# Expert rows gathered by an inverse list, alternating edge blocks and a ring of five weight sets in a two-layer graph network

## The chip, the cores and the metric

The kernel runs on one core of one Trainium2 chip. The metric is the time of one execution on the device, in microseconds; shown is the median of the runs.

## What is computed

Two layers over a graph of 625 nodes with 256 features and 20625 edges (two directions and loops). Each layer adds a graph part and a mixing part to x, and then a mixture of experts with two experts per node. Cut to what bears on the change:

```python
# layer 0, experts: 8 of 256 -> 1024 -> 256, two per node
xn = layernorm(x)
y_e = gelu((xn * ln_g[e] + ln_b[e]) @ W1[e] + b1[e]) @ W2[e] + b2[e]
x = x + sum over the node's two experts of weight * y_e
# layer 1, graph part: three aggregates over the edges into each node
bases = layernorm(x) @ W_bases                     # 625 x 128
agg_sym, agg_sum, agg_max = segment_sum / segment_max(bases[src], dst)
# layer 1, mixing part: keys, values, queries (dense), then
# layer 1, experts: 64 of 256 -> 512 -> 256, two per node
h = relu(xn @ W1[e] + b1[e]);  y_e = h @ W2[e] + b2[e]
x = x + sum over the node's two experts of gate * y_e
```

## The kernel before

The 625 nodes lie as 5 tiles of 125 (`NT`, `TP`). Each engine runs its own program in the order in which its code is written; semaphores join them. No planner moves instructions. The stages, with the places that the change touches:

- **Lists and layer 0** (to about 350 us). ScalarE's `zero_rows` writes zeros over the scratch table `xs` (4 MB) and over the rest of `fys`.
- **First dispatch.** A router on TensorE and VectorE gives each node its two experts and, in `rowf`, a row for each of the two copies of it: copies of one expert stand together, in blocks of 128 rows (`blkexp` holds the expert of a block). `put` holds these rows as integers. GpSimd's `dispatch` scatters the normalised rows `xn` to `xs` by ten indirect DMAs, of 125 rows of 1 KB each. ScalarE then loads 128 rows of `xs` per block into one of two `fx`. Meanwhile TensorE and VectorE work out the expert bias (`expert_bias`: the combine weights times b2) and the degrees of the nodes and their prefix sums (products with `ones` and `tri`, results `deg`, `first`, `ends`), which the edge stage needs.
- **Expert blocks.** 14 blocks as a rule (`NFULL`), with two slots for W1 and W2 (1 MB each). T(s) (`turn_block`) turns the rows of a block by TensorE's transposes, VectorE scales them into fxT (`keep_block`), H(s) (`block_hidden`) makes the first product, ScalarE the gelu, R(s) (`block_result`) the second product, VectorE copies it (`keep_y`), ScalarE stores it to `fys`. TensorE's order is H(s), R(s−1), T(s+1). SP loads W1 behind H two blocks ago and then W2 behind R two blocks ago, in one line.
- **Fetch.** GpSimd gathers each node's two results from `fys` by ten indirect DMAs into `ya` and `yb`, and VectorE adds them to x (`add_results`).
- **Edge stage.** 41 blocks of 512 edges, sorted by their end. The messages are `bases[src]` with features on partitions. They come two ways: by products with a one-hot of the source nodes (15 matmuls; VectorE's `one_hot` builds 1024 columns), or by GpSimd's gathers of rows from `btab`, which TensorE transposes. Pairs of blocks take the two ways in turn. VectorE's scan (`running_max`) then forms a running maximum that starts anew where a flag from `new_node` says so; TensorE turns the runs back (`turn_runs`), ScalarE copies them and SP stores them to `rtab`. SP's code for block b: load of the flags for b+3 (a ring of three), then the store of block b, which waits for `run_out`. From block 23 on VectorE also weighs node tiles between scans (`weigh`, operations over 1280 elements).
- **Second dispatch**, as the first, by `put` and ten scatters; rows whose slots overflow go to spare places.
- **Sets of experts.** 32 sets of two experts, 2 MB each, with a ring of three weight sets in SBUF. Sets 0 and 1 are loaded before the edge stage, set 2 when `c_out` has reached 14, the others as a slot comes free: SP loads W1, GpSimd W2. ScalarE loads the rows from `xs` (three slots). T, H, the turn of the hidden rows, and R follow as above, with the bias of the experts made ahead of them.
- **Last fetch** from `ys`, the sum, and the output.

The lines that the steps below name most: L671 the scatters, L1114 and L1120 the degree products, L1076 T, L1088 H, L1099 R, L2061 fxT, L526 and L530 SP's loads of W1 and W2; in the edge stage L1223 the products with the one-hot, L1230 and L1240 the transposes, L2298 the scan, L2126 the one-hots, L550 and L586 SP's flags and stores; in the sets L1324 T, L1335 H, L1358 R, L599 and L722 the reloads of W1 and W2.

Of the kernel before, what the change touches and what calls it, by code (L numbers as in the profile page):

```python
# [55 lines left out]
NDB = -(-NMB // 2)  # L56
PE_DB = [d for d in range(NDB) if d % 2 == 0]
# [39 lines left out]
def gps_kernel(nc, a):  # L97
    with ExitStack() as ctx:
# [116 lines left out]
        put = sb("put", [TP, 2, NT], U32)  # L215
# [40 lines left out]
        arep = late[:, 1024:1792].bitcast(BF16).rearrange("p (s n) -> p s n", s=3)  # L256
        runs = late[:, 1792:2816].rearrange("p (s n) -> p s n", s=2)
        turned_runs = late[:, 2816:3840].rearrange("p (s n) -> p s n", s=2)
        got = late[0:TP, 2816:2816 + NT * DB].rearrange("p (t d) -> p t d", t=NT)
# [18 lines left out]
        zerow = zerob[:, :].bitcast(F32).unsqueeze(1)  # L278
        xe = flat[:, 0:3 * D].rearrange("p (s d) -> p s d", s=3)
# [4 lines left out]
        ew = shared[:, :].rearrange("p (s w e n) -> p s w e n", s=3, w=2, e=2)  # L284
# [13 lines left out]
        xs = nc.dram_tensor("xs", [SPARE + 2 * N, D], F32, kind="Internal")  # L298
# [10 lines left out]
        dchain, achain, pchain = sem("dve_step"), sem("act_step"), sem("pool_step")  # L309
# [15 lines left out]
        arep_loaded = [sem(f"arep_loaded{i}") for i in range(3)]  # L325
        rows_got = [sem("rows_got0"), sem("rows_got1")]
# [25 lines left out]
        fw2_loaded = [sem("fw2_loaded0"), sem("fw2_loaded1")]  # L352
        fy_stored = [sem("fy_stored0"), sem("fy_stored1")]
        xs_zero, put_ready, xs_put = sem("xs_zero"), sem("put_ready"), sem("xs_put")
        xe_loaded = [sem(f"xe_loaded{i}") for i in range(3)]
        ew1_loaded = [sem(f"ew1_loaded{i}") for i in range(3)]
        ew2_loaded = [sem(f"ew2_loaded{i}") for i in range(3)]
        ew2_more = [sem(f"ew2_more{i}") for i in range(3)]
# [90 lines left out]
        def _(sp):  # L449
# [69 lines left out]
            f2v = a["L0_ffn_W2"].rearrange("e (c p) d -> e p c d", p=128)  # L519
            sp.wait_ge(blk_ready, 1)  # L520

            def block_weights(s, c):
# [5 lines left out]
                if c >= 2:  # L528
                    sp.wait_ge(b_y, no(s, c, -1))
                sp.dma_start(fw2[:, c % 2], f2v[bass.ds(e, 1)].rearrange("o p c h -> p (o c) h")  # L530
                             ).then_inc(fw2_loaded[c % 2], 16)
# [10 lines left out]
            def load_sources(i):  # L542
                d = PE_DB[i]
                n = min(2 * MB, E - d * 2 * MB)
                sp.dma_start(srep[:, i % 2, 0:n], row_ap(src_list.ap()[d * 2 * MB:d * 2 * MB + n], TP)
                             ).then_inc(srep_loaded[i % 2], 16)

            def load_flags(b):
                n = edges_in(b)
                sp.dma_start(arep[:, b % 3, 0:n], row_ap(new_node.ap()[b * MB:b * MB + n])  # L550
                             ).then_inc(arep_loaded[b % 3], 16)
# [4 lines left out]
            for b in range(3):  # L556
                load_flags(b)
# [5 lines left out]
            for s in range(2):  # L563
                sp.dma_start(ew[:, s, 0], w1v[s]).then_inc(ew1_loaded[s], 16)
                sp.dma_start(ew[:, s, 1], w2v[s]).then_inc(ew2_loaded[s], 16)
# [3 lines left out]
            with sp.If(slow > 0):  # L569
                for i in range(2):  # L570
                    sp.wait_ge(srep_loaded[i], 16)
                for i in range(3):
                    sp.wait_ge(arep_loaded[i], 16)
                sp.nop()
            with sp.Else():
                for b in range(NMB):
                    i = PE_DB.index(b // 2) if b // 2 in PE_DB and b % 2 == 0 else None
# [1863 lines left out]
```

## Time and profile before

| What | us |
|---|---|
| Median of 3 runs | 1082.61 (1081.18 to 1084.16) |
| The profiled execution, its own time | 1087.43 |
| Span of its trace | 1085.7 |
| Busy: TensorE, VectorE, ScalarE, GpSimd | 731.7, 504.2, 181.0, 336.3 |
| Mean granted clock of TensorE (of 1) | 0.839 |
| DMA: 153.16 MB, mean over the span | 141 GB/s |
| DMA's busy share from 800 to 870 us | 0.16 |

The page cuts the span into 40 slices of 27 us, and says for each how busy every engine was, which clock TensorE was granted and what the DMA engines moved; the timeline gives single instructions with the idle time before them and what ended it; windows give the same for stretches. A busy share of one engine over the whole span says little here, since each stage has another limit.

### The profile page before, as it was taken

What the parts mean: (1) busy time and instruction counts of PE and PEld (TensorE: products, weight loads), DVE (VectorE), ACT (ScalarE), POOL (GpSimd) and SP (SyncE); (2) the same over time, 40 slices, a digit from 0 to 9 for tenths busy, and PEclk for the clock granted to TensorE, in tenths of its full rate; (3) what the DMA queues carried; (4) which work ended last, traced back from release to release, by engine and by line L of the source; (5) the groups of instructions that cost most, each with busy time, mean ns of one, the idle gap of its engine ahead of it and who ended that gap; (6) DMA issues with size and microseconds to landing.
All of it is one profiled execution on the core that took longest, in us unless ns stands there. A gap on an engine that the chain in (4) does not pass through costs nothing.

```text
span 1085.7 us, 11873 instructions
## 1 busy us (share of the span) xinstructions
PE 731.7 (67%) x4099; PEld 529.6 (49%) x4099; DVE 504.2 (46%) x1062; ACT 181.0 (17%) x355; POOL 336.3 (31%) x340
## 2 busy tenths in 40 slices
PE   2467663989987488888318788777332388888770
PEld 2344553868776487777306455433222244444430
DVE  7449999376752611111233356488366422222211
ACT  1112212224221003222100021111100011111110
POOL 3236655577651120000313525363200411111113
PEclk9989876989999559999757989888655589999995
DMA  3420500000000246777641345464220179999952
GB/s 115 109 83 8 191 1 1 1 1 1 2 1 2 72 140 213 261 266 261 176 123 31 84 117 135 119 162 129 82 78 1 48 276 414 411 413 412 413 217 72
DMA packets 102288, 153.16 MB, mean 141 GB/s; under 512 B 12826, under 2 KB 78128, under 8 KB 102221
## 3 DMA queue, kind: packets, MB, share of 16 engines
q1 hardware_dynamic: 67814, 94.18, 26.0%
q0 software_dynamic: 15968, 41.15, 10.8%
q10 hardware_dynamic: 18438, 16.97, 4.7%
q8 instruction: 37, 0.61, 0.2%
q14 instruction: 31, 0.25, 0.1%
HBM read 127.45 MB, written 24.78 MB: 140 GB/s over the span
## 4 chain that ended last, share of the span: by engine, by line
PE 42%; DVE 24%; DMA 17%; issue 4%; POOL 3%; ACT 1%; DVEq 1%; SPq 0%; ACTq 0%; POOLq 0%
DMA big<-xs 10%; PE ps L1223 6%; PE ps L1088 4%; DVE big L1884 4%; PE ps L903 4%; DVE big L1612 4%; PE ps L1099 4%; PE ps L948 3%; DVE ya L1612 3%; PE ps L1335 3%; DMA arena<-in_L_ffn_W_dram 2%; PE ps L790 2%; PE ps L1358 2%; DVE arena L2298 2%; PE ps L889 2%
## 5 line engine op out<-in xcount | busy, mean ns | idle before, releaser
L948 PE MATMUL ps<-big 125*128 125x208 bf16 x825 | 97.6, 280 | 39.4 <-DVE big L1612 30.5
L948 PEld LDWEIGHTS ps<-big 125*128 125x128 bf16 x825 | 83.7, 109 | 57.2 <-DVE big L1612 36.1
L1223 PE MATMUL ps<-arena,early 125*128 125x512 bf16 (+1 forms) x315 | 79.8, 414 | 20.5 <-DVE arena L2298 15.2
L1884 DVE TENSOR_SCALAR big<-iota,srcf 125x640 bf16<-125x640 f16 x165 | 78.8, 533 | 2.0
L2298 DVE TENSOR_TENSOR_SCAN arena<-arena,ps 128x512 f32<-128x512 bf16 (+1 forms) x41 | 51.6, 1258 | 57.6 <-PE ps L1240 29.4
L1612 DVE TENSOR_TENSOR big<-ps,b1cols 128x512 f32<-128x512 f32 x32 | 22.1, 691 | 119.7 <-PE ps L1344 119.7
L722 POOL DMA_DIRECT2D arena<-in_L_ffn_W_dram x29 | 20.5, 706 | 155.0 <-PE ps L1358 155.0
L1088 PE MATMUL ps<-big,arena 128*128 128x128 f32 x448 | 55.9, 285 | 17.9 <-DVE big L2061 11.4
L647 POOL TENSOR_TENSOR arena<-arena,picks 125x400 f32 x28 | 37.2, 1330 | 89.2 <-ACT picks L1439 87.4
L1335 PE MATMUL ps<-arena,big 128*64 128x512 f32 x256 | 64.5, 626 | 0.2 <-DVE big L2385 0.2
L706 POOL DMA_INDIRECT lwo<-btab,srcs x40 | 39.5, 988 | 80.6 <-issue 50.5
L1088 PEld LDWEIGHTS ps<-big,arena 128*128 128x128 f32 x448 | 53.4, 199 | 21.2 <-issue 14.3
L1223 PEld LDWEIGHTS ps<-arena,early 125*128 125x128 bf16 x315 | 32.8, 108 | 61.9 <-issue 18.8
L1358 PE MATMUL ps<-arena,big 128*64 128x256 f32 x512 | 61.7, 384 | 1.3 <-issue 1.3
L671 POOL DMA_INDIRECT xs<-xn,put x20 | 24.1, 1204 | 115.1 <-DVE put L2369 67.1
L1612 DVE TENSOR_TENSOR big<-big 125x624 bf16<-125x624 bf16 (+2 forms) x63 | 58.2, 924 | 0.2
L903 PE MATMUL ps<-arena,xn 125*128 125x250 f32 (+1 forms) x240 | 50.7, 361 | 5.5 <-ACT tmpf L1429 4.2
L1358 PEld LDWEIGHTS ps<-arena,big 128*64 128x64 f32 x512 | 37.5, 139 | 33.9 <-issue 20.5
L740 PE MATMUL ps<-ident,xn 125*128 125x125 f32 x30 | 7.0, 419 | 68.1 <-DVE xn L1656 68.1
L2070 DVE COPY big<-ps 128x256 f32<-128x256 f32 x14 | 5.9, 425 | 100.9 <-PE ps L1099 100.9
L706 POOL DMA_INDIRECT kphi<-btab,srcs x40 | 40.9, 1023 | 37.2 <-PE ps L1230 26.2
L677 POOL DMA_INDIRECT ya<-fys,get x5 | 6.6, 1326 | 143.0 <-issue 143.0
(345 smaller groups left out, 1345.0 us busy)
## 6 DMA issues: line engine op xcount, KB each, us to landing
arena<-in_L_ffn_W_dram SPq DMA_DIRECT2D x63, 1024.0 KB, 9.1
arena<-in_L_ffn_W_dram POOLq DMA_DIRECT2D x29, 1024.0 KB, 11.1
rtab<-arena SPq DMA_DIRECT2D x40, 256.0 KB, 3.0
big<-xs ACTq DMA_DIRECT2D x46, 128.0 KB, 10.8
arena<-new_node SPq DMA_DIRECT2D x40, 128.0 KB, 4.2
xs<-zerob ACTq DMA_DIRECT2D x4, 1024.0 KB, 8.5
ys<-big ACTq DMA_DIRECT2D x32, 128.0 KB, 9.7
arena<-src_list SPq DMA_DIRECT2D x10, 250.0 KB
```

The source lines that it names most:

```text
L647: pool.tensor_tensor(adj5[:, 0:5, :, win], adj5[:, 0:5, :, win], rows_of(g, 0, 5), ALU.add).then_inc(flush_step, 1)
L706: pool.indirect_dma_start(fetched[i % 2][:, j, :], None, btab.ap(), bass.IndirectOffsetOnAxis(ap=srcs[:, 8 * d + j:8 * d + j + 1].bitcast( ...
L903: m = pe.matmul(ps[:, 6, 0:(t1 - t0) * TP], xn[:, s, c * 128:(c + 1) * 128], adj5[:, b, s, t0 * TP:t1 * TP], start=(s == 0), stop=(s == NT ...
L948: m = pe.matmul(psflat[:, at:at + KC * WIN], ohs[:, s, u, t * TP:t * TP + 128], weighted[:, s, u].rearrange("p k n -> p (k n)"), start=fir ...
L1088: m = pe.matmul(ps[:, 2 + 2 * (c % 2) + h, m_ * 128:(m_ + 1) * 128], fw1[:, c % 2, k, (4 * h + m_) * 128:(4 * h + m_ + 1) * 128], fxT[:, c ...
L1099: m = pe.matmul(ps[:, 6 + c % 2, 0:D], fh[:, c % 2, k, :], fw2[:, c % 2, k, :], start=(k == 0), stop=(k == 7))
L1223: m = pe.matmul(ps[:, 6 + b % 2, 0:n], split[:, t, k, :], onehot[:, i % 2, t, (b % 2) * MB:(b % 2) * MB + n], start=(k == 0 and t == 0), s ...
L1335: m = pe.matmul(ps[64 * e:64 * e + 64, 2 + s % 2, :], xeT[:, s % 2, k, 64 * e:64 * e + 64], ew[:, s % 3, 0, e, k * H1:(k + 1) * H1], start ...
L1358: m = pe.matmul(ps[64 * e:64 * e + 64, 6 + s % 2, 0:D], hact[:, s % 2, k, 64 * e:64 * e + 64], ew[:, s % 3, 1, e, k * D:(k + 1) * D], star ...
L1612: return v.tensor_tensor(out, p, q, op)
L1884: return v.tensor_scalar(ohs[:, s, u, :], iota16[0:EP, :], col, None, ALU.is_equal)
L2298: v.tensor_tensor_scan(runs[:, b % 2, 0:n], arep[:, b % 3, 0:n], ps[:, 6 + b % 2, 0:n], runs[:, (b - 1) % 2, MB - 1:MB] if b else -3e38, A ...
```

## The change

- The scatter into `xs` is gone. SP stores `xn` plainly to `xn_rows` (once per layer). VectorE's `place` splits each row number into its block and its place in the block, and builds one-hots of both, the block's one weighted with the node's number; ten matmuls on TensorE sum them to the inverse list `spots` (which node stands at which place). GpSimd gathers each block's 128 rows by `spots` straight into `fx` (layer 1: `xe`, now four slots). ScalarE loads no rows and writes no zeros to `xs`.
- `expert_bias` is cut into `expert_gates`, which stays, and the products with b2, which stand behind the last block or set. The degree products stand behind the blocks too; the prefix takes 5 matmuls in place of 15.
- In the block loop TensorE's order is H(s), T(s+1), R(s−1), VectorE makes fxT ahead of the copy of R, and W2 of all blocks but the first two comes from GpSimd, behind R two blocks ago.
- Edge blocks take the two ways one by one (even by one-hot, odd by gather). The flags have a ring of four, GpSimd counts its gathers by halves, and SP stores a block's runs two blocks later.
- The ring of weight sets in layer 1 has five places; sets 2 to 4 are loaded at the point where set 2 was. GpSimd issues the rows of set s and then W2 of set s.

```diff
-            def dispatch(n):
-                pool.wait_ge(put_ready, n + 1)
-                for k in range(2):
-                    for t in range(NT):
-                        pool.indirect_dma_start(xs.ap(), bass.IndirectOffsetOnAxis(ap=put[:, k, t:t + 1], axis=0),
-                                                xn[:, t, :], None).then_inc(xs_put, 16)
+            def gather_rows(dst, n, col, sem_):
+                pool.indirect_dma_start(dst, None, xn_rows[n].ap(),
+                                        bass.IndirectOffsetOnAxis(ap=spots[:, col:col + 1], axis=0)
+                                        ).then_inc(sem_, 16)
+            def second_weights(b):
+                if b >= 2:
+                    e = pool.value_load(blkexp[0:1, b:b + 1], min_val=0, max_val=E0 - 1)
+                    pool.wait_ge(b_y, b - 1)
+                    pool.dma_start(fw2[:, b % 2], f2v[bass.ds(e, 1)].rearrange("o p c h -> p (o c) h")
+                                   ).then_inc(fw2_more[b % 2], 16)
+            def feed_blocks(b0, b1):
+                for b in range(b0, b1 + 1):
+                    if b < b1:
+                        if b >= 2:
+                            pool.wait_ge(b_xT, b - 1)
+                        gather_rows(fx[:, b % 2, :], 0, b, fx_loaded[b % 2])
+                    if b > b0:
+                        second_weights(b - 1)
...
+            def place(nb, count):          # TensorE
+                pe.wait_ge(spot_ready, count)
+                for i in range(2 * NT):
+                    m = pe.matmul(ps[:, 7, 0:nb], spot_row[:, i, :], spot_col[:, i, 0:nb], start=(i == 0),
+                                  stop=(i == 2 * NT - 1))
...
             def block_step(s, c):
                 block_hidden(s, c)
+                if not is_last(s):
+                    turn_block(ahead(s), c + 1)
                 if c not in (0, NFULL):
                     block_result(back(s), c - 1)
-                if not is_last(s):
-                    turn_block(ahead(s), c + 1)
...
+            def place(nb, count):          # VectorE
+                done(v.tensor_scalar(step128[:, 0:nb], iota_f[0:TP, 0:nb], 128.0, None, ALU.mult))
+                done(tt(cols, each, step128[:, 0:nb].unsqueeze(1).to_broadcast([TP, 2 * NT, nb]), ALU.is_ge))
+                done(v.tensor_reduce(spot_blk, cols, AX.X, ALU.add))
+                done(v.tensor_scalar(spot_blk, spot_blk, -1.0, None, ALU.add))
+                mark(tt(cols, iota_f[...], spot_blk[...], ALU.is_equal))
+                done(v.scalar_tensor_tensor(out=spot_low, in0=spot_blk, scalar=-128.0, in1=spot_f, op0=ALU.mult,
+                                            op1=ALU.add))
+                mark(tt(spot_row, iota_f[...], spot_low[...], ALU.is_equal))      # 10 x 128
+                done(tt(cols, cols, who[...], ALU.mult))
+                v.memset(held[0:1, :], 0.0).then_inc(spot_ready, 1)
+                dve.wait_ge(spot_mm, count)
+                v.tensor_copy(spots[:, 0:nb], ps[:, 7, 0:nb]).then_inc(spots_out, 1)
...
+                for b in range(NMB):       # SP, edge stage
+                    if b % 4 == 0 and b // 4 + 2 < NSET:
+                        sp.wait_ge(onehot_ready, b // 4 + 1)
+                        load_sources(b // 4 + 2)
+                    if b + 4 < NMB:
+                        sp.wait_ge(run_step, b + 1)
+                        load_flags(b + 4)
+                    if b >= 2:
+                        store_runs(b - 2)
...
-            for s in range(3, E1 // 2):
-                sp.wait_ge(s_h, s - 2)
+            for s in range(RING, E1 // 2):
+                sp.wait_ge(s_h, s - RING + 1)
...
+            for s in range(E1 // 2):       # GpSimd, sets
+                if s >= 4:
+                    pool.wait_ge(s_xT, s - 3)
+                gather_rows(xe[s % 4], 1, s, xe_loaded[s % 4])
+                if s < RING:
+                    continue
+                pool.wait_ge(s_y, s - RING + 1)
+                pool.dma_start(ew[s % RING][1], w2v[s]).then_inc(ew2_more[s % RING], 16)
```

The program's rows show the moves at three places. GpSimd before, at the first dispatch and the fetch behind the blocks:

```order
L671 DMA xs<-xn,put 5346x256 x10
L435 TENSOR_LOAD nblocks
L435 ISA x2
L436 COMPARE_AND_BRANCH
L436 UNCONDITIONAL_BRANCH
L438 UNCONDITIONAL_BRANCH
L677 DMA ya<-fys,get 125x256 x5
L677 DMA yb<-fys,get 125x256 x5
```

GpSimd after, from the same place on:

```order
L684 DMA big<-xn_rows,spots 128x256 x4
L699 TENSOR_LOAD blkexp
L699 ISA x2
L701 ISA
L701 DMA arena<-in_L_ffn_W_dram 128x8x256
L684 DMA big<-xn_rows,spots 128x256
L699 TENSOR_LOAD blkexp
```

Between the dispatch and the fetch GpSimd had nothing to do; now it issues a row gather (L684) and W2 (L701) for each block.

TensorE before, from the end of the prefix products (L1120) into the blocks (L1076 is T, L1088 H, L1099 R):

```order
L1120 MATMUL ps<-cnt,ones 125x1 x4
L1120 MATMUL ps<-cnt,tri 125x1
L1122 MATMUL ps<-ones,unsorted 1x1
L1039 MATMUL ps<-zerob 128x1
L1076 MATMUL ps<-ident,big 128x128 x2
L1088 MATMUL ps<-big,arena 128x128 x16
L1039 MATMUL ps<-zerob 128x1
L1076 MATMUL ps<-ident,big 128x128 x2
L1088 MATMUL ps<-big,arena 128x128 x16
L1099 MATMUL ps<-arena,big 128x256 x8
L1039 MATMUL ps<-zerob 128x1
```

TensorE after, at the same place (L1065 is the product for the inverse list, L1127 T, L1139 H, L1153 R):

```order
L1065 MATMUL ps<-arena,kphi 128x17 x10
L1090 MATMUL ps<-zerob 128x1
L1127 MATMUL ps<-ident,big 128x128 x2
L1139 MATMUL ps<-big,arena 128x128 x16
L1090 MATMUL ps<-zerob 128x1
L1127 MATMUL ps<-ident,big 128x128 x2
L1139 MATMUL ps<-big,arena 128x128 x16
L1090 MATMUL ps<-zerob 128x1
L1127 MATMUL ps<-ident,big 128x128 x2
L1153 MATMUL ps<-arena,big 128x256 x8
L1139 MATMUL ps<-big,arena 128x128 x16
```

The bias and degree products are gone from ahead of T(0), ten matmuls for the list stand there, and from the third block on T comes ahead of R.

TensorE in the edge stage before (L1223 the product with the one-hot, L1230 the transposes of gathered rows, L1240 those of the runs):

```order
L1223 MATMUL ps<-arena,early 128x512 x15
L1240 MATMUL ps<-ident,arena 128x128 x4
L1223 MATMUL ps<-arena,early 128x512 x15
L1240 MATMUL ps<-ident,arena 128x128 x4
L1230 MATMUL ps<-ident,lwo 128x128 x4
L1240 MATMUL ps<-ident,arena 128x128 x4
L1230 MATMUL ps<-ident,lwo 128x128 x4
L1240 MATMUL ps<-ident,arena 128x128 x4
```

And after, a little behind the start of the stage (L1283, L1289 and L1299 are the same three):

```order
L1283 MATMUL ps<-arena,early 128x512 x15
L1299 MATMUL ps<-ident,arena 128x128 x4
L1289 MATMUL ps<-ident,lwo 128x128 x4
L1299 MATMUL ps<-ident,arena 128x128 x4
L1283 MATMUL ps<-arena,early 128x512 x15
L1299 MATMUL ps<-ident,arena 128x128 x4
L1289 MATMUL ps<-ident,kphi 128x128 x4
L1299 MATMUL ps<-ident,arena 128x128 x4
```

Two blocks by one-hot no longer follow each other.

## Rows read from the trace of the kernel before

**Rows 1.** Windows: each engine's busy us (instructions), granted clock, DMA share, GB/s.

```profile
403.00:527.00 124.00, 108.10 (x711) 97.54 (x711) 14.99 (x39) 33.30 (x113) 0.00 (x0) 0.98 0.66 230
...
870.00:1054.00 184.00, 155.46 (x960) 80.96 (x960) 48.58 (x96) 30.68 (x64) 20.48 (x29) 0.98 0.95 375
```

**Rows 2.** Timeline, first dispatch: start, us, engine, line, operation, out<-in, idle before.

```profile
373.18 0.16 DVE L2045 CAST put<-rowf 125x5 uint32<-125x5 f32 x1
...
374.42 1.39 POOL L671 DMA_INDIRECT xs<-xn,put  x1 [42.53 <-issue]
...
374.94 1.21 PE L1023 MATMUL ps<-ident,picks 125*8 125x125 f32 x5 [6.47 <-DVE picks L1612]
...
382.33 10.66 PE L1114 MATMUL ps<-ones,arena 125*125 125x1 f32 x50 [0.51 <-DVE x L1612]
...
400.29 0.67 PE L1076 MATMUL ps<-ident,big 128*128 128x128 f32 x2
...
403.01 0.77 PE L1088 MATMUL ps<-big,arena 128*128 128x128 f32 x2 [2.05 <-DVE big L2061]
```

**Rows 3.** Timeline of TensorE, expert blocks.

```profile
419.24 3.81 PE L1088 MATMUL ps<-big,arena 128*128 128x128 f32 x32 [1.09 <-issue]
422.89 3.62 PE L1099 MATMUL ps<-arena,big 128*128 128x256 f32 x16
...
426.43 0.41 PE L1076 MATMUL ps<-ident,big 128*128 128x128 f32 x2
...
516.22 3.84 PE L1088 MATMUL ps<-big,arena 128*128 128x128 f32 x32 [1.14 <-DMA arena<-in_L_ffn_W_dram]
```

**Rows 4.** Groups by line, TensorE, expert blocks: busy us, mean ns, idle before, releasers.

```profile
L1088 PE MATMUL ps<-big,arena 128*128 128x128 f32 x448 | 55.9, 285 | 17.9 <-DVE big L2061 11.4 <-DMA arena<-in_L_ffn_W_dram 4.4 <-issue 2.2
```

**Rows 5.** The page, costliest groups: GpSimd's loads of 1 MB.

```profile
L722 POOL DMA_DIRECT2D arena<-in_L_ffn_W_dram x29 | 20.5, 706 | 155.0 <-PE ps L1358 155.0
```

**Rows 6.** DMA issues, expert blocks: count, KB, median us to landing.

```profile
big<-xs ACTq DMA_DIRECT2D x12, 128.0 KB, 6.2
```

**Rows 7.** Waits of VectorE, 602 to 771 us: total us, times, longest.

```profile
DVE arena L2298 <- PE ps L1240: 29.4, 14, 6.4
DVE arena L2298 <- DMA arena<-new_node: 14.0, 6, 4.1
```

**Rows 8.** Timeline, a stretch of the edge stage with the weighing.

```profile
736.60 6.30 PE L1223 MATMUL ps<-arena,early 125*128 125x512 bf16 x15 [3.13 <-DVE arena L2298]
...
738.25 1.47 DVE L1612 TENSOR_TENSOR arena<-weights,big 125x1280 f32<-125x1280 f32 x1
...
743.18 3.40 PE L1223 MATMUL ps<-arena,early 125*128 125x512 bf16 x15
...
743.57 1.28 DVE L2298 TENSOR_TENSOR_SCAN arena<-arena,ps 128x512 f32<-128x512 bf16 x1 [2.33 <-PE ps L1240]
...
744.77 2.05 DVE L2126 TENSOR_SCALAR arena<-arena,nodeid 125x1024 bf16<-125x1024 f16 x5
...
752.79 2.74 PE L1223 MATMUL ps<-arena,early 125*128 125x512 bf16 x6 [3.13 <-DVE arena L2298]
```

**Rows 9.** Timeline, second dispatch.

```profile
850.65 1.22 POOL L671 DMA_INDIRECT xs<-xn,put  x1 [67.12 <-DVE put L2369]
...
870.17 1.13 PE L1324 MATMUL ps<-ident,big 128*128 128x128 f32 x4 [10.44 <-DMA big<-xs]
```

**Rows 10.** One line's starts; timeline of TensorE; DMA issues, 860 to 1054 us.

```profile
L1335 PE MATMUL ps<-arena,big x256: 592/592/1116, 871.5 to 1047.3; 128*64 128x512 f32 x128
...
897.21 1.94 PE L1335 MATMUL ps<-arena,big 128*64 128x512 f32 x8
...
arena<-in_L_ffn_W_dram POOLq DMA_DIRECT2D x29, 1024.0 KB, 11.1
...
xs<-xn,put POOLq DMA_INDIRECT x4, 3.7
```

**Rows 11.** Timeline, the fetch behind the blocks.

```profile
558.30 2.07 DVE L2110 SCALAR_TENSOR_TENSOR x<-yb,gate,x 125x256 f32<-125x256 f32 x5 [6.44 <-DMA yb<-fys,get]
```

More of the change, by code:

```diff
@@ L55 @@
 NMB = -(-E // MB)
-NDB = -(-NMB // 2)
-PE_DB = [d for d in range(NDB) if d % 2 == 0]
+NSET = -(-NMB // 4)
+NGOT = NMB // 4
 EPS = 1e-5
@@ L283, in gps_kernel @@
         ye = flat[:, 3328:3328 + 3 * D].rearrange("p (s d) -> p s d", s=3)
-        ew = shared[:, :].rearrange("p (s w e n) -> p s w e n", s=3, w=2, e=2)
+        EW_AT = ((0, 2048), (4096, 6144), (8192, 10240), (12288, 14336), (16384, 19584))
+        ew = [[arena[:, at:at + 2048].rearrange("p (e n) -> p e n", e=2) for at in pair] for pair in EW_AT]
+        RING = len(EW_AT)
         lst = sb("lst", [128, KD, 6])
@@ L555, in _ @@
                 load_sources(i)
-            for b in range(3):
+            for b in range(4):
                 load_flags(b)
@@ L570, in _ @@
                 for i in range(2):
-                    sp.wait_ge(srep_loaded[i], 16)
-                for i in range(3):
+                    sp.wait_ge(srep_loaded[i], 32)
+                for i in range(4):
                     sp.wait_ge(arep_loaded[i], 16)
@@ L575, in _, with store_runs @@
             with sp.Else():
-                for b in range(NMB):
-                    i = PE_DB.index(b // 2) if b // 2 in PE_DB and b % 2 == 0 else None
-                    if i is not None and i + 2 < len(PE_DB):
-                        sp.wait_ge(onehot_ready, i + 1)
-                        load_sources(i + 2)
-                    if b + 3 < NMB:
-                        sp.wait_ge(run_step, b + 1)
-                        load_flags(b + 3)
+                def store_runs(b):
                     sp.wait_ge(run_out, b + 1)
@@ L686, in rest @@
             def rest():
+                feed_blocks(NFULL, NBLK)
                 for q in range(2):
@@ L1066, in _ @@
             slots(E0)
-            expert_bias(E0, b2e0)
+            place(NBLK, 1)
             def turn_block(s, c):
@@ L2044, in _ @@
                 mark(v.tensor_copy(get[:, k, :], rowf[:, :, k]))
-                m = v.tensor_copy(put[:, k, :], rowf[:, :, k])
-                if k:
-                    m.then_inc(put_ready, 1)
-                else:
-                    mark(m)
-            expert_bias(E0, sel0)
+            for k in range(2):
+                mark(v.tensor_copy(spot_f[:, k * NT:(k + 1) * NT], rowf[:, :, k]))
+                mark(v.tensor_copy(who[:, k * NT:(k + 1) * NT], nodeid[:, :]))
+            place(NBLK, 1)
+            expert_gates(E0, sel0)
             def expert_of(s, c):
@@ L2128, in one_hot @@
                 m.then_inc(onehot_ready, 1)
+            expert_bias(E0)
             one_hot(0)
             one_hot(1)
+            dve.wait_ge(p_mm, 1)
+            done(v.tensor_copy(deg[:, :], ps[0:TP, 0, 0:NT]))
+            done(v.tensor_scalar(cnt[:, :], deg[:, :], 1.0, None, ALU.subtract))
+            v.tensor_scalar(miss[:, :], cnt[:, :], 0.0, -BIG, ALU.is_equal, ALU.mult).then_inc(p_out, 1)
+            dve.wait_ge(p_mm, 2)
+            mark(v.tensor_copy(first[:, :], ps[0:TP, 0, 0:NT]))
+            mark(v.tensor_copy(loose[:, :], ps[0:1, 1, 0:1]))
+            step.wait()
+            done(tt(nt2[:, :], first[:, :], cnt[:, :], ALU.add))
+            done(v.tensor_scalar(nt2[:, :], nt2[:, :], -1.0, 0.0, ALU.add, ALU.max))
+            v.tensor_copy(ends[:, :], nt2[:, :]).then_inc(p_out, 1)
+            dve.wait_ge(p_out, 2)
             done(add_results(0))
```

264 lines of the change are left out of this document (131 added, 133 removed).

## The prediction

> **What bounds the kernel now.** I read the page's slices first, to cut the span into stages, and then each stage with the view that shows its limit. In the stage of the expert blocks (403 to 527 us) TensorE is busy 108 of 124 us at a granted clock of 0.98, and the DMA engines only 0.66 [rows 1]: TensorE sets the pace, with holes. In the stage of the 32 sets of two experts (870 to 1054) the DMA share is 0.95 over the whole and TensorE has 29 us to spare [rows 1]: memory sets the pace. The two dispatches ahead of these stages are chains through GpSimd: the reader sees ten scatters between a list on VectorE and the first product. In the edge stage (602 to 771) VectorE's scan passes from block to block, and its waits tell the limit [rows 7].
>
> **First dispatch.** Now: the list `put` is complete at 373.34, GpSimd starts 1.08 later, and T(0), the first transpose of a block, starts at 400.29, H(0), its first expert product, at 403.01 [rows 2]. Between lie ten scatters, the row load behind them, and on TensorE the bias (374.94 to 382.33) and the degree products. Afterwards: VectorE builds one-hots. `place` has nine operations; the large one (1280 elements) takes 1.47 as the operation of that size in [rows 8], for the others I estimate 0.2 to 0.3, somewhat over the 0.16 of the put with its five columns [rows 2]; with two more copies 3.9, to 377.2. Ten products, 20 instructions at the 0.213 of the degree products (10.66/50, [rows 2]), 4.3 us: 381.5, the copy 0.4: 381.9. GpSimd starts 1.08 later, 383.0. The row gather of 128 rows then lands after 3.7 (what a scatter took on idle queues, [rows 10]) to 6.2 (row loads beside weights, [rows 6]); I take 5.2, since 4 MB of weights started at 373 and are mostly in: T(0) at 388.2. T(0) to H(0) is 2.72 as now: 390.9. **−12.1**; the ends of the landing and 1 us on the products give −10 to −14.
>
> **Blocks.** Now one block takes (516.22 − 419.24)/11 = 8.82 us; of it H and R (the second product) take 7.19 from the start of H to the start of T, T 0.42 [rows 3], 7.6 without a hole. The holes stand ahead of H: 17.9 in the stage, 11.4 of them for VectorE's fxT, which can only start after T, and 4.4 for a weight load [rows 4]. With T ahead of R, fxT(s+1) is made under R(s−1) (3.6 us against about 1.5 for the hole), so this wait has cover; so does the copy of R, which moves behind it. I take 7.7: 11 × (8.82 − 7.7) = **−12.3**. Without a hole at all it would be −13.4; if only the fxT waits go, −11.4.
>
> The price is on GpSimd, which now issues per block a gather and the second weights W2. A 1 MB load from GpSimd took 0.706 us now [rows 5], but with 256 runs of 4 KB; W2 has 1024 runs of 1 KB. Bounds: 0.7, or in proportion to the runs 2.8, or at a scatter's 1.22/125 = 9.8 ns per row [rows 9], 10.0. I take 0.7 to 2.8, since 256 runs at 9.8 ns would be 2.5 and the row says 0.706: the direct load doesn't pay per run as the scatter does. With 2.8 and 1.2 for the gather GpSimd is busy 4.0 of 7.7 us, which TensorE's work covers. W2(b) is issued behind R(b−2) and has H, T, R, H, T, some 11.4 us, to land, against 11.1 for GpSimd's loads in the saturated stage and 6.2 for the rows here [rows 6, 10].
> The Trainium skill (DMA: Bandwidth & Descriptors, "Issuing engines are not separate DMA queues") says that issuing from several engines saves only the sequencer's time for the issue. By it W2's move is worth nothing in bandwidth; the share of 0.66 in [rows 1] agrees that bandwidth isn't what is short here, and the sum above takes its gain from the holes alone.
>
> **Moved work.** The bias (374.94 to 382.33, 7.4) and the degrees (to 400.29, 18 with their VectorE steps; fewer now, 5 products in place of 15 at the end) stand behind the last block, under the fetch: the second half of the fetched rows is used at 558.30, after 6.4 us of idle time on VectorE, so the first half's use (2.1) has to end only by then [rows 11]. The last R ends at 527; 7.4 + about 15 is 550, and the first use may start as late as 556. Cost 0; if the cover went, each us beyond 556 would count, at most 18 for the degrees. The second layer's bias lies under the last fetch, 7.4 of 13 us: 0. The zero writes that go had no reader waiting in the stage they ran in: 0.
>
> **Edge blocks.** VectorE's scans wait 14.0 us for flags (6 times) and 29.4 for TensorE's transposes of the runs, which follow the scan before [rows 7]. Flags now queue on SP behind a store that waits for the same block; with a ring of four and the store two blocks later they are issued right after a scan. I take somewhat under half of the 14.0 as won (−6), since TensorE is often the next one late. In the stretch with the weighing (709 to 771, by the trace some 62 us) four blocks take 16.2 us (736.60 to 752.79); of the pair made by one-hots the first block runs at 6.30 after a hole of 3.13, the second at 3.40 [rows 8]. VectorE's own work in four blocks is 4 × 1.28 + 2.05 + 4 × 1.48 = 13.1. Alternating blocks give TensorE a product while a gathered block is scanned; I take 15.0, −1.2 in each of 62/16.2 = 3.8 groups, **−4.5**, together **−10.5**. Bounds: 0 (flags land as late, the holes move) and −25 (−14 for all flags, −11 for 13.1 to 13.3 in each group).
>
> **Second dispatch.** Now: GpSimd's first scatter at 850.65, T(0) at 870.17 [rows 9]. The list is complete some 0.3 ahead of the scatter; eight small operations of about 0.2 go from it and two copies come, so it stands at about 849.1. `place` is 4.0 here, its wider operations being larger (estimate): 853.1; products 4.4, copy 0.4: 857.9. GpSimd follows 0.4 later and the rows land after 3.7 on idle queues [rows 10]: 862.1. **−8.0**; with a landing of 6.2 −6, at best −9.
>
> **Ring of five.** 29 sets are reloaded now, at (1047.3 − 1.35 − 897.21)/26 = 5.72 us each, 1.35 being the step from H(31)'s first to its last product [rows 10]. Afterwards 27, and sets 2 to 4 (6 MB) come in the stage ahead (800 to 870), whose DMA share stands as 0.16 in the table of the profile. 2 × 5.72 = **−11.4**; −9 if the start, where all five are resident, leaves the queues a gap, −13 if the last sets run faster too.
>
> **Sum.** −12.1 − 12.3 − 10.5 − 8.0 − 11.4 = −54.3, from the profiled execution's 1087.4 (span 1085.7 and 1.7 around it): 1033.1. The median of the runs is 4.8 below that execution: **1028**.
>
> **Rivals.** (1) The edge stage gains nothing: the scan still waits for TensorE after every scan (29.4 against 14.0 in [rows 7] speaks for it), and a product after a hole runs slow. 1028 + 10.5 = 1039. (2) The rows stand behind the weights: GpSimd issues gather(b+2) only after W2(b), in one queue. From R(b−2)'s end T(b+2) is one step and one H (3.65) away, so the step is at least 0.7 + 1.2 + landing − 3.65. With the 11.1 of [rows 10] it is 9.35, with the 6.2 of [rows 6] 4.5, no limit. At 9.35 to 11.5 (2.8 for the issue): 1028 + 11 × (1.65 to 3.8) = 1046 to 1070. The DMA share of 0.66 speaks for the shorter landing.
> The Trainium skill (DMA: Bandwidth & Descriptors, "Two DMAs through the same engine are not ordered") says that descriptors of one queue start in order. By it the rows would wait for W2's reads, the mechanism of rival (2); no row of this kernel has a gather behind a 1 MB load of 1 KB runs.
> (3) Slower: W2's 1024 runs cost GpSimd the scatter's 9.8 ns each, 10.0 us per load. The step is then 10.0 + 1.2 + 6.2 − 3.65 = 13.8, or 18.7 with a landing of 11.1: 1028 + 11 × (6.1 to 11.0) = 1095 to 1149. Against it speaks the 0.706 of [rows 5], for it that no load of such short runs has gone through GpSimd. It is slower than before from a step of 7.7 + 54.3/11 = 12.6 us on. (4) More in the edge stage: alternating brings it to VectorE's own work, −25 in place of −10.5: 1013.
>
> **Numbers.** Forecast 0.58, own range 1017 to 1038 (the bounds of the dispatches and the ring, and the edge stage's −4 to −18). Rival 1: 0.16, rival 2: 0.11, rival 3: 0.04, rival 4: 0.11. Range 1010 to 1050: it takes in rivals 1 and 4 and the near end of 2, leaves out rival 3 and most of 2, and some of the far ends. About 0.3% (3.2 us) is what a measurement of this kernel can tell from no change. All cases but rival 3 are faster, and 0.02 is left for small sums of the far ends: faster 0.94, within 0.3% 0.02, slower 0.04.
>
> **What the profile would show.** Right: H(0) at 390 to 392; steps of 7.6 to 7.8 between block products with no VectorE hole; GpSimd's W2 at under 3 us; the first use of fetched rows 20 to 23 us behind the last R; fewer waits of the scan for flags; T(0) of the sets 43 us ahead of 870.17 (the four terms before the ring), and 27 reloads at 5.7. Wrong: a step over 9 us with T waiting for row gathers (rival 2) or GpSimd busy throughout (rival 3); the edge stage at its 169 us (rival 1); the degrees' end after the fetch; holes on the DMA engines in the first sets. The forecast would fall most by the blocks' new queue on GpSimd, the one place where a shared engine takes on work that it didn't have.

## The result and the profile after

The changed kernel takes 1028.49 us (median of 4 runs, 1028.39 to 1030.15), the kernel before 1083.15: a ratio of 0.950, 95% interval 0.948 to 0.952. The forecast was 1028, in a range of 1010 to 1050. The total came out right; its terms didn't, as the stages show. They are cut at the same events in both traces (H(0), the copy of the last R, the first product of an edge block, the last scan, T(0) of the sets, the end of the last R, the end):

| Stage | before, us | after, us | change | forecast |
|---|---|---|---|---|
| to H(0) | 403.0 | 390.2 | −12.9 | −12.1 |
| blocks | 124.0 | 105.6 | −18.4 | −12.3 |
| fetch, norm, products | 75.4 | 72.4 | −3.0 | 0 |
| edge blocks | 168.4 | 155.1 | −13.3 | −10.5 |
| to T(0) of the sets | 99.4 | 90.5 | −8.9 | −8.0 |
| sets | 183.4 | 181.3 | −2.1 | −11.4 |
| last fetch, output | 32.1 | 31.8 | −0.4 | 0 |

They add up to −59, some 4 more than the medians differ by, since the profiled execution of before was 4.3 over the median of 1083.15 and the one of after on its own. Which stage holds that surplus no row tells, so a difference of 3 us in one stage is not read as an effect.

The timeline of the changed kernel's first dispatch (GpSimd's first row gather, T(0), H(0)) answers to [rows 2]:

```profile
383.65 1.14 POOL L684 DMA_INDIRECT big<-xn_rows,spots  x1 [50.70 <-DVE spots L2032]
...
388.29 0.67 PE L1127 MATMUL ps<-ident,big 128*128 128x128 f32 x2
...
390.15 5.61 PE L1139 MATMUL ps<-big,arena 128*128 128x128 f32 x32 [1.19 <-DVE big L2120]
```

The chain runs as worked out, within 0.8 us at each point: 383.65, 388.29 and 390.15 against 383.0, 388.2 and 390.9.

One step of the blocks, from TensorE's timeline (L1139 is H, L1127 T, L1153 R), answers to [rows 3]; under it GpSimd's groups by line for the stage, and then the median landing of the rows and of both weights there:

```profile
404.56 3.73 PE L1139 MATMUL ps<-big,arena 128*128 128x128 f32 x32
...
408.16 0.42 PE L1127 MATMUL ps<-ident,big 128*128 128x128 f32 x2
408.41 3.62 PE L1153 MATMUL ps<-arena,big 128*128 128x256 f32 x16
411.87 3.73 PE L1139 MATMUL ps<-big,arena 128*128 128x128 f32 x32
```

```profile
L684 POOL DMA_INDIRECT big<-xn_rows,spots x14 | 13.8, 986 | 63.4 <-DVE spots L2032 50.7 <-PE ps L1127 9.3 <-issue 3.4
L701 POOL DMA_DIRECT2D arena<-in_L_ffn_W_dram x12 | 11.1, 924 | 65.5 <-PE ps L1153 65.5
```

```profile
arena<-in_L_ffn_W_dram POOLq DMA_DIRECT2D x12, 1024.0 KB, 7.0
arena<-in_L_ffn_W_dram SPq DMA_DIRECT2D x11, 1024.0 KB, 7.2
...
big<-xn_rows,spots POOLq DMA_INDIRECT x10, 6.1
```

No row of the step has idle time in brackets: from H to H 7.31 us pass, eleven times over. W2's 1024 runs cost GpSimd 0.92 us, against 0.71 for 256 [rows 5], so neither proportion nor the scatter's price per row holds, and it rests for most of the stage.

In the sets the reader looks at three views. TensorE's waits (us in total, times, longest), the landings, and the windows about the last load, with the DMA share as the last number but one:

```profile
PE ps L1383 <- DMA big<-xn_rows,spots: 27.2, 23, 4.2
```

```profile
arena<-in_L_ffn_W_dram POOLq DMA_DIRECT2D x27, 1024.0 KB, 17.5
...
big<-xn_rows,spots POOLq DMA_INDIRECT x32, 17.3
```

```profile
975.00:980.00 5.00, 5.00 (x34) 2.58 (x32) 1.42 (x3) 0.96 (x2) 0.00 (x0) 1.00 1.02 401
980.00:985.00 5.00, 5.00 (x36) 2.61 (x34) 1.48 (x4) 0.96 (x2) 0.00 (x0) 1.00 0.26 98
```

Three such lines of the kernel before, whose rows came by ScalarE's queue (L1324 is T):

```profile
PE ps L1324 <- DMA big<-xs: 36.1, 24, 10.4
...
big<-xs ACTq DMA_DIRECT2D x32, 128.0 KB, 12.2
...
1045.00:1050.00 5.00, 5.00 (x35) 2.61 (x32) 1.12 (x2) 1.25 (x3) 0.00 (x0) 1.00 0.17 60
```

T (L1383) waits for its rows 23 times: a gather of 128 KB, issued behind W2 in GpSimd's queue, lands after 17.3 us, where the scatters on idle queues took 3.7 [rows 10] and the row loads on ScalarE's queue 12.2 with the DMA engines as full (a share of 1.03 in the middle of both stages). The waits alone prove nothing, since T waited 24 times and 36.1 us for rows before the change too; what they cost `rows_ahead` below tells. The last load lands at about 981, but the last R ends at 995.1, some 14 us later; before, the loads ended at about 1045 and the last R at 1053.6, 9 us later. Counted from T(0), the loads end some 167 us on, against 175 before: the ring did take load time away, about 8 us, and TensorE handed back 5 us of it at the end. That is less than the 11.4 forecast; the DMA engines also fill later. One window of before and one of after, both from about 10 us behind T(0) on, show it:

```profile
880.00:885.00 5.00, 5.00 (x37) 2.54 (x33) 1.45 (x3) 0.96 (x2) 0.78 (x1) 1.00 0.96 333
```

```profile
824.00:829.00 5.00, 5.00 (x36) 2.57 (x34) 1.45 (x3) 0.96 (x2) 1.74 (x2) 1.00 0.61 214
```

### The profile page after: what moved, and what is told of

Read it like the earlier page. It is cut to its first block, busy times and chain, and to the rows that moved or that the text cites. A ratio compares the mean times of both kernels' runs of the same rounds, so it can differ in the third digit from the quotient of the medians.

```text
span 1026.8 us, 11948 instructions
## 1 busy us (share of the span) xinstructions
PE 722.7 (70%) x4119; PEld 527.2 (51%) x4119; DVE 512.7 (50%) x1078; ACT 180.7 (18%) x355; POOL 367.6 (36%) x376
## 4 chain that ended last, share of the span: by engine, by line
PE 45%; DVE 26%; DMA 13%; issue 4%; POOL 3%; ACT 1%; DVEq 0%; POOLq 0%; SPq 0%; ACTq 0%
DMA big<-xn_rows,spots 11%; PE ps L1283 5%; PE ps L1139 5%; PE ps L1153 5%; DVE big L1923 4%; PE ps L946 4%; DVE big L1651 4%; PE ps L991 3%; PE ps L1394 3%; PE ps L833 3%; DVE ya L1651 3%; PE ps L1417 2%; DVE arena L2359 2%; PE ps L932 2%; PE ps L957 2%
## 5 line engine op out<-in xcount | busy, mean ns | idle before, releaser
L684 POOL DMA_INDIRECT big<-xn_rows,spots x46 | 45.1, 981 | 147.3 <-DVE spots L2032 125.2
L1283 PE MATMUL ps<-arena,early 125*128 125x512 bf16 (+1 forms) x315 | 77.4, 403 | 21.3 <-DVE arena L2359 16.3
L2359 DVE TENSOR_TENSOR_SCAN arena<-arena,ps 128x512 f32<-128x512 bf16 (+1 forms) x41 | 51.6, 1258 | 47.5 <-PE ps L1299 36.2
L1394 PE MATMUL ps<-arena,big 128*64 128x512 f32 x256 | 66.5, 643 | 0.0
L1283 PEld LDWEIGHTS ps<-arena,early 125*128 125x128 bf16 x315 | 31.1, 104 | 62.3 <-DVE arena L2359 19.6
L1139 PE MATMUL ps<-big,arena 128*128 128x128 f32 x448 | 54.2, 281 | 2.3 <-DVE big L2120 2.3
L1139 PEld LDWEIGHTS ps<-big,arena 128*128 128x128 f32 x448 | 53.9, 197 | 3.5 <-issue 2.9
L743 POOL DMA_INDIRECT kphi<-btab,srcs x40 | 41.2, 1030 | 34.3 <-PE ps L1289 23.6
L664 POOL TENSOR_TENSOR arena<-arena,weights 125x400 f32 x27 | 32.6, 1206 | 52.4 <-ACT weights L1498 50.7
L1651 DVE TENSOR_TENSOR big<-iota_f,dstw 125x48 bf16<-125x48 f32 x55 | 17.0, 309 | 68.5 <-PE ps L991 67.2
L1153 PE MATMUL ps<-arena,big 128*128 128x256 f32 x224 | 50.6, 380 | 0.0
```

The source lines that it names most:

```text
L664: pool.tensor_tensor(adj5[:, 0:5, :, win], adj5[:, 0:5, :, win], rows_of(g, 0, 5), ALU.add).then_inc(flush_step, 1)
L743: pool.indirect_dma_start(fetched[i % 2][:, 4 * h + j, :], None, btab.ap(), bass.IndirectOffsetOnAxis(ap=srcs[:, c:c + 1].bitcast(U32), ax ...
L1139: m = pe.matmul(ps[:, 2 + 2 * (c % 2) + h, m_ * 128:(m_ + 1) * 128], fw1[:, c % 2, k, (4 * h + m_) * 128:(4 * h + m_ + 1) * 128], fxT[:, c ...
L1153: m = pe.matmul(ps[:, 6 + c % 2, 0:D], fh[:, c % 2, k, :], fw2[:, c % 2, k, :], start=(k == 0), stop=(k == 7))
L1283: m = pe.matmul(ps[:, 6 + b % 2, 0:n], split[:, t, k, :], onehot[:, i % 2, t, h * MB:h * MB + n], start=(k == 0 and t == 0), stop=(k == 2 ...
L1394: m = pe.matmul(ps[64 * e:64 * e + 64, 2 + s % 2, :], xeT[:, s % 2, k, 64 * e:64 * e + 64], ew[s % RING][0][:, e, k * H1:(k + 1) * H1], st ...
```

## The experiments

Twelve kernels, each the changed one but for its edit. Differences below are those of the ratios to the kernel before (which ran beside each), times 1083 us.

**Blocks: the order, or W2's queue?** `turn_last` puts T behind R again and the copy of R ahead of fxT:

```diff
                 block_hidden(s, c)
-                if not is_last(s):
-                    turn_block(ahead(s), c + 1)
                 if c not in (0, NFULL):
                     block_result(back(s), c - 1)
+                if not is_last(s):
+                    turn_block(ahead(s), c + 1)
```

> The changed kernel with TensorE's old block order, H(s), R(s-1), T(s+1), and VectorE's copy of R ahead of fxT again; W2 stays on GpSimd. If the order makes the gain of the blocks, the holes for fxT ahead of H come back: 1.0 to 1.2 us in each of 12 blocks, 12 to 14 us more than the changed kernel, steps of 8.4 to 8.6 us. If W2's move to GpSimd made it, steps stay under 7.8 and the time within 5 us of the changed kernel.

It takes 1046.65 us, ratio 0.965 (0.9625 to 0.9674): 16 us more, somewhat over the 12 to 14 expected. The group by line of H shows the holes again:

```profile
L1139 PE MATMUL ps<-big,arena 128*128 128x128 f32 x448 | 56.0, 286 | 16.9 <-DVE big L2120 12.4 <-issue 4.5
```

Its steps are 8.8 us, as before the change: W2 on GpSimd gives nothing while T follows R.

`w2_sp` keeps the new order and gives W2 back to SP:

```diff
-                if c < 2:
-                    sp.dma_start(fw2[:, c % 2], ...).then_inc(fw2_loaded[c % 2], 16)
+                if c >= 2:
+                    sp.wait_ge(b_y, no(s, c, -1))
+                sp.dma_start(fw2[:, c % 2], ...).then_inc(fw2_loaded[c % 2], 16)
...
-                    if b > b0:
-                        second_weights(b - 1)
```

> The changed kernel with W2 of all blocks loaded by SP again, behind W1 and behind R two blocks ago; GpSimd only gathers the rows. The new order stays. If SP's line matters, W1(c+1) can be issued only when R(c-2) is done, 7.4 us ahead of H(c+1), about its landing time of 6 to 7.6: waits of 0.3 to 0.8 us ahead of H, 4 to 9 us more in all. If the move only saves issue time, the time is that of the changed kernel within 1.5 us and the step stays at 7.3.

1038.89 us, ratio 0.9589 (0.9551 to 0.9627): 9.5 us more, just over the 4 to 9 expected. The holes are now waits for W1:

```profile
L1138 PE MATMUL ps<-big,arena 128*128 128x128 f32 x448 | 56.1, 286 | 11.3 <-DMA arena<-in_L_ffn_W_dram 9.0 <-DVE big L2116 2.3
```

From H(0) to the copy of the last R the two traces have 123.7 and 118.0 us, the changed kernel 105.6, the kernel before 124.0. So neither part has its gain alone: the order is worth some 6 with W2 on SP and 18 with it on GpSimd, and W2's move nothing with the old order and 12 with the new one. The corner with neither part is the kernel before itself, which also takes its rows by ScalarE; no run has that corner with the gathered rows, so the 6 and the nothing are a little less sure than the 18 and the 12.

**Sets: what is the ring worth?** `ring3` has one line changed, `RING = 3` in place of `len(EW_AT)`.

> The changed kernel with a ring of three weight sets in place of five, all else kept (rows gathered by GpSimd, four row slots). By the forecast's term the ring is worth two loads of a set, 11.4 us: 1040. By the trace of the changed kernel the stage from T(0) to the last R took 181.3 us, only 2.1 less than before, so my theory is that most of the term isn't there: the queues end earlier but TensorE stands further behind them at the end. Then 2 to 5 us more, 1030 to 1034.

1075.13 us, ratio 0.9922 (0.9891 to 0.9953): 46 us more. Both theories fell. The rows again, in its waits:

```profile
PE ps L1383 <- DMA big<-xn_rows,spots: 55.9, 22, 5.8
```

With three sets GpSimd's wait for R(s−3) ends only one step of TensorE (4.5 us without waits) ahead of T(s+1), whose rows are issued behind it and behind W2(s) and land after 7.8 us. The middle of the stage in `ring3` and, under it, in the changed kernel (the last numbers are TensorE's granted clock, the DMA share and GB/s):

```profile
840.00:1030.00 190.00, 142.15 (x806) 70.67 (x804) 40.93 (x81) 25.30 (x53) 45.62 (x53) 0.90 0.92 330
```

```profile
840.00:975.00 135.00, 112.60 (x700) 58.85 (x702) 36.34 (x72) 22.33 (x47) 40.28 (x47) 0.99 1.03 411
```

The DMA share falls to 0.92. The granted clock falls to 0.90, and H's products take 79.0 us in all in place of 66.5, so part of the 46 us is slower products between the waits; no run separates the two. `rows7` gave the rows seven slots in place of four:

```diff
+        xe += [spare_rows[:, k * D:(k + 1) * D] for k in range(3)]
...
-                if s >= 4:
-                    pool.wait_ge(s_xT, s - 3)
+                if s >= XE:
+                    pool.wait_ge(s_xT, s - XE + 1)
```

> The changed kernel with seven slots for gathered rows of the sets in place of four (three more in a tile that is free by then; three semaphores were merged for it), so that a gather is issued up to seven sets ahead. If T waits because its rows stand behind W2 in GpSimd's queue (27.2 us of waits in the changed kernel), the waits move to the weights, TensorE runs closer to the loads, and the 13.8 us between the last load and the last R shrink to about 9: 3 to 5 us less, 1023 to 1026. If these waits only show the full queues, the time is the same within 1.5 us.

1029.41 us, ratio 0.9484 (0.9461 to 0.9507): the same within its interval. It decides nothing: rows of s+1 still stand behind the wait for R(s−5) in GpSimd's program, slots or no slots. `rows_ahead` turns this line:

```diff
+            for s in range(RING + 2):
+                rows_of(s)
-            for s in range(E1 // 2):
-                ...gather_rows(xe[s % XE], 1, s, xe_loaded[s % XE])
+            for s in range(RING, E1 // 2):
+                if s + 2 < E1 // 2:
+                    rows_of(s + 2)
                 pool.wait_ge(s_y, s - RING + 1)
                 pool.dma_start(ew[s % RING][1], w2v[s]).then_inc(ew2_more[s % RING], 16)
```

> The changed kernel with seven row slots as in rows7, and GpSimd's line turned: rows of set s+2 are issued ahead of its wait for R(s-5), where the changed kernel issues rows of s+1 behind that wait and behind W2(s). In rows7 the slots were there, but the line still held the gathers back, so it tested nothing. If rows queued behind W2 hold T, TensorE now runs as far ahead as weights allow, only the last set is left when the last load lands (tail of 13.8 us down to 5 to 9): 5 to 9 us less than the changed kernel, 1020 to 1024. If the queues alone set the time, the same within 1.5 us.

1025.39 us, ratio 0.9461 (0.9438 to 0.9485): 4 us less, just short of the 5 to 9 expected, the intervals just touching. TensorE's waits and the window behind the last load:

```profile
PE ps L1423 <- DMA arena<-in_L_ffn_W_dram: 20.6, 16, 1.5
PE ps L1389 <- DMA big<-xn_rows,spots: 4.8, 2, 4.3
```

```profile
980.00:985.00 5.00, 5.00 (x34) 2.43 (x32) 1.35 (x3) 0.96 (x2) 0.00 (x0) 1.00 0.43 164
```

R (L1423) now waits for weights, T for rows only at the start, and the last R ends at 990.7, about 9 us behind the last load. From T(0) to there 175.9 us pass, against 181.3 in the changed kernel and 181.2 in `rows7`, which has the same slots. `ring3_ahead` does the same (rows of s+3 ahead of the wait, four slots) with a ring of three:

> The changed kernel with a ring of three weight sets as in ring3, but the rows of set s+3 are issued ahead of GpSimd's wait for R(s-3) (four row slots). ring3 took 46 us more, which neither theory had. My new theory: with three sets the gather of s+1 stands behind a wait that ends only two steps ahead of its T. Then nearly all of the 46 us go here and what is left is the worth of the ring by itself: 2 to 12 us over the changed kernel, 1030 to 1040. If the short ring itself cost the 46, it stays above 1065.

1033.33 us, ratio 0.9535 (0.9504 to 0.9566): 3.7 us over the changed kernel, 42 under `ring3`, and 8 over `rows_ahead`; from T(0) to the last R 184.3 us. Its loads, two sets more, end some 178 us behind T(0), those of `rows_ahead` some 167. So the ring by itself, with rows out of the line, is worth 8 us; as the change has it, with rows in the line, it is what keeps GpSimd's gathers from costing 46.

**Edge blocks: alternation or flags?** `store_now` stores runs at once (`store_runs(b)` in place of `store_runs(b - 2)`).

> The changed kernel with SP storing the runs of block b right behind the flags of b+4, in place of two blocks later; the ring of four flags and the alternation stay. The scan's waits for flags were 14.0 us before and are gone after. If the later store freed the flags, 4 to 9 us come back, with waits of the scan for new_node. If the fourth place of the ring did it, the time is the same within 1.5 us.

1030.2 us, ratio 0.9506 (0.9475 to 0.9536): the same. `flags3` has three flag places in place of four, and loads the flags of b+3.

> The changed kernel with a ring of three flag places, flags of b+3 behind the scan of b; alternation and the stores two blocks later stay. store_now showed that the later store alone is worth nothing beside four places. If either of the two is enough, the time is the same within 1.5 us. If the fourth place is what counts, waits of the scan for new_node come back and 3 to 8 us with them.

1030.49 us, ratio 0.9526 (0.9501 to 0.9551): 2.7 us more by the ratio, over the 1.5 that I had set for "the same" but within the 0.3% that can be told from no change. Its scans' stretch is the same (149.9 us against 150.0), with no wait for flags. `flags3_now` has both edits.

> The changed kernel with a ring of three flag places and the store of block b right behind the flags of b+3, SP's line as before the change; the alternation stays. pairs gave back 5.5 us of the 13.2 that the scans' stretch became shorter, so flags and stores should hold the other 7.7: 6 to 9 us more, 1034 to 1038, with some 14 us of scan waits for new_node. If the alternation alone makes flags harmless, within 1.5 us of the changed kernel.

1033.78 us, ratio 0.9551 (0.9516 to 0.9585): 5.4 us more, a little under the 6 to 9 expected, and 157.7 us from the first scan to the last. Its scan's waits, with the flags back, answer to [rows 7]:

```profile
DVE arena L2356 <- PE ps L1296: 31.4, 11, 6.1
DVE arena L2356 <- DMA arena<-new_node: 10.9, 6, 2.9
```

Either the fourth place or the later store is enough; together they win no more than one. `pairs` has blocks in pairs again, with flags as after the change:

```diff
-                i, h = b // 4, b // 2 % 2
-                if b % 2 == 0:
+                i, h = b // 4, b % 2
+                if b % 4 < 2:
```

> The changed kernel with edge blocks in pairs again (two by one-hot, two by gather); four flag places, gathers counted by halves and the later stores stay. Four blocks of the stretch with the weighing take 14.5 us in the changed kernel and took 16.2 before. If the alternation made that, 5 to 8 us come back (1.5 in each of 4 groups and some in the blocks ahead of them). If the flags made it all, 0 to 2 us.

1034.87 us, ratio 0.9559 (0.9525 to 0.9593): 6.3 us more, 155.5 us between first and last scan. The timeline of `pairs` and, under it, of the changed kernel shows the one-hot product (L1283) behind the longest hole of a group, for blocks 32, 36 and 40:

```profile
695.96 4.73 PE L1283 MATMUL ps<-arena,early 125*128 125x512 bf16 x15 [3.14 <-DVE arena L2359]
...
710.57 5.94 PE L1283 MATMUL ps<-arena,early 125*128 125x512 bf16 x15 [3.13 <-DVE arena L2359]
...
726.40 2.01 PE L1283 MATMUL ps<-arena,early 125*128 125x145 bf16 x15 [3.13 <-DVE arena L2359]
```

```profile
693.81 5.10 PE L1283 MATMUL ps<-arena,early 125*128 125x512 bf16 x15 [2.66 <-DVE arena L2359]
...
708.29 4.91 PE L1283 MATMUL ps<-arena,early 125*128 125x512 bf16 x15 [2.65 <-DVE arena L2359]
...
721.45 1.12 PE L1283 MATMUL ps<-arena,early 125*128 125x145 bf16 x15 [1.51 <-DVE arena L2359]
```

In `pairs` the hole is half a microsecond longer and the product behind it takes up to 5.94. But the group from block 32 to 36 lasts nearly as long in both, 14.6 us against 14.5; from block 36 to 40 it is 15.8 against 13.2. So most of the loss stands at the end of the stage: from the scan of block 32 to the last scan 28.1 us pass in `pairs` and 23.6 in the changed kernel, 4.5 of the 5.5 us by which the stretch of all scans differs.

**Moved work.** `bias_ahead` puts `expert_bias(E0)` and the degree products with VectorE's steps ahead of the blocks, as in the old program order.

> The changed kernel with the layer-0 bias and the degree products ahead of the blocks again; the rest stays. If their place under the fetch costs nothing there and holds T(0) up here, T(0) comes 14 to 20 us later (the row gather needs 5.8 us anyway) and the fetch gets no shorter, since the rows land 30 us behind the last R: 13 to 19 us more, 1041 to 1047. If the fetch was stretched by them, the stage behind the blocks shrinks by 3 us or more and the loss is under 12 us.

1046.33 us, ratio 0.9665 (0.9641 to 0.9688): 18 us more. From its timelines, T(0) and the use of the second fetched half:

```profile
406.29 0.67 PE L1141 MATMUL ps<-ident,big 128*128 128x128 f32 x2
```

```profile
545.56 2.07 DVE L2169 SCALAR_TENSOR_TENSOR x<-yb,gate,x 125x256 f32<-125x256 f32 x5 [7.50 <-DMA yb<-fys,get]
```

T(0) comes 18 us later, later even than before the change (400.29 in [rows 2]), and the rows are used 30.8 us behind the copy of the last R, against 30.3 with the work under the fetch. In this stage the list without the move would have lost.

**A version that goes further.** `better` is `rows_ahead` with the fetch behind the blocks freed:

```diff
+            for k in range(2):
+                sp.wait_ge(y_got[k], 16 * NT)
             for s in range(2):
                 sp.dma_start(ew[s][0], w1v[s]).then_inc(ew1_loaded[s], 16)
...
             one_hot(1)
+            add_results(0, (0,))
             dve.wait_ge(p_mm, 1)
...
+            done(add_results(0, (1,)))
             dve.wait_ge(p_mm, 2)
```

> rows_ahead (rows of the sets issued ahead of GpSimd's wait, seven slots), and the fetch behind the blocks freed: SP issues the weight sets 0 and 1 (4 MB) only when the fetched rows are in, and VectorE adds each half of the fetched rows before the degree steps that wait on TensorE. If the fetched rows land late because the 4 MB go beside them (10.7 and 12.1 us before against 4.0 at the last fetch), the second half is added at about 520 in place of 526 and the time falls by another 4 to 6 us from 1025.4: 1019 to 1022. If the degree products behind the blocks set the end of this stage anyway, 1 to 2 us: 1024.

1019.38 us, ratio 0.9419 (0.9391 to 0.9446): 9 us less than the changed kernel, clear of its interval. The landing of the fetched rows (last column) and their use in `better`:

```profile
ya<-fys,get POOLq DMA_INDIRECT x5, 4.4
yb<-fys,get POOLq DMA_INDIRECT x5, 4.2
```

```profile
518.81 2.06 DVE L2164 SCALAR_TENSOR_TENSOR x<-yb,gate,x 125x256 f32<-125x256 f32 x5
```

In the changed kernel they landed after 10.8 and 12.9 us, beside 4 MB of weights, and the second half was used at 526.00. The norm behind the rows starts at 522.31 in `better`, when the degree steps end, and not at 520.87, when the rows are added: now the degrees set the end of this stage. The two edits stand together in `better`, so no run tells how much of the gain is whose.

## Why the prediction was right, and where it wasn't

- **First dispatch** (−12.1, measured −12.9): right within a microsecond in each step, with small errors that cancel: GpSimd started 0.65 later than counted, and T(0) to H(0) took 1.86 in place of 2.72. `bias_ahead` shows that the gain rests on the moved work.
- **Blocks** (−12.3, measured −18.4): the mechanism was right, the term too small. I took 7.7 for a step from 7.6 "without a hole". It is 7.31: with fxT made under R, R follows T and H follows R with no ramp between, 3.6 + 0.25 + 3.46. That is 0.39 × 11 = 4.3 us; the rest (1.8) is in the first two steps, which the sum didn't count.
- **W2 on GpSimd**: I gave its move no gain, and called the holes the order's. `w2_sp` shows that 12 of the 18 go when SP has W2 again: with the new order SP can issue W1(c+1) only when R(c−2) is done, and H waits 9.0 us for it. The Trainium skill (DMA: Bandwidth & Descriptors, "Issuing engines are not separate DMA queues") counts only the issue time as a gain of a second issuing engine. The measurement differs: what is won is the wait of one load that no longer holds up the next in one engine's program.
- **Rival 2** (rows behind the weights) didn't happen in the blocks, where rows land after 6.1 us, and did in the sets, where I hadn't looked for it and where it costs some 5 us. The Trainium skill (same page, "Queues, rings and completion order") says that the DMA engines take turns between queues and work through one queue's ring in order. The landing of 17.3 us for rows in the ring of W2 agrees with it, against 12.2 for rows on ScalarE's queue before; in `rows_ahead` the rows land no sooner (22 to 23 us), they are only issued earlier. That the turn-taking is the cause no run isolates.
- **Rival 3** fell by the row of W2's issues, 0.92 us.
- **Moved work** (0): right, with less cover than counted. VectorE ended the degree steps at 522.57 and the second half landed at 526.00, so 1.3 us of cover are left after the first half's use, not 6. The first use came 27 us behind the last R, not 20 to 23; TensorE stands idle for 5.0 us ahead of the moved products, in which the profile shows no wait, and which the sum didn't have:

```profile
500.66 1.20 PE L1074 MATMUL ps<-ident,picks 125*8 125x125 f32 x5 [4.99 <-issue]
```

- **Edge blocks** (−10.5, measured −13.3): both parts were there, so neither rival 1 nor rival 4 came. The alternation was put at −4.5 and gives −5.5 of the scans' stretch (`pairs`), but I had spread it evenly over the groups with the weighing, and 4.5 of the 5.5 stand in the last eight blocks: that its size came out is in part luck. The flags were put at −6 and give −7.7 (`flags3_now`). As the sum had reckoned, a part of the waits for flags turns into waits for TensorE's transposes: these are 31.4 us in `flags3_now` and 36.2 in the changed kernel.
- **Second dispatch** (−8.0, measured −8.9): right.
- **Ring of five** (−11.4, measured −2.1): the step that failed. I counted two loads less and a queue that stays full to the end, and took TensorE's distance from the queue as given. The two loads themselves are worth what I counted: some 11 us lie between the loads' ends of `ring3_ahead` and `rows_ahead`. What the sum put at nothing stands at the two ends of the stage. At the start the DMA engines fill later than before (a share of 0.61 against 0.96), and against the kernel before the loads end only some 8 us earlier; my bound of −9 had named such a gap, and why it came no run isolates. At the end rows in GpSimd's line hold T back, so that three sets are left to work off when the last load lands; this tail is 5 us longer than before, and `rows_ahead` wins 5 us of it back.

The total came out at 1028 by luck, because these errors cancel: the ring 9 too large, against blocks 6 and edge blocks 3 too small. By stages the change won 4.7 us more than the terms add up to, nearly the 4.8 that the sum took off at its end for the surplus of the profiled execution. What made 3 us of difference between the fetch and the first edge block stays open (1 us stands ahead of the use of the second half, 2 behind it); no run aimed at it.

## What to carry to other kernels

Look at an engine's program as one line: a transfer issued behind a wait starts when that wait ends, however many slots are free for it, and two loads that wait for different events belong in different lines. When a ring gets deeper, count the distance between the last load and the last product too, not only the loads saved. Where a chain is shortened, find what else ends beside it, as the bias and the degrees did here; without their move the shorter chain was worth nothing.

## What the runs showed of the hardware

- A 1 MB load issued by GpSimd takes 0.71 us of its time with 256 runs and 0.92 with 1024; a gather of 128 rows takes 0.99.
- A gather of 128 KB lands after 3.3 us on nearly idle queues (second dispatch), after 6.1 beside the weights of the blocks, and after 17.3 behind 1 MB loads in its own queue with all DMA engines full (share 1.03).
- The parts of the blocks' change are far from additive in these traces: 0 and 6 us alone, 18 together.
